# Graph attention with layer norm: three steps of four graphs a group, with scores and transposes in the same four PSUM banks

## The diff under test

A group now has three steps, one for each head chunk, and a step does that chunk for all four graphs. The scores of four graphs fill the four score banks whole. The transposes of the chunk before are written into the same four banks, one for each graph, once VectorE has read all scores of the step; the bank that the transposes had becomes a third projection bank. The ring of probabilities grows from 6 to 12 units. Only the first two q and k projections of the next group are done in this group; the other four are done in the next group's first step. The output projection of a group moves to the second and third step of the next one, and its normalisation to the one after that.

```diff
-    STEPS = UNITS // 2
+    STEPS = NC
-    A_RING, E_RING, PT_RING = 4, 6, 4
+    A_RING, E_RING, PT_RING = 4, 12, 4
-        ps_probsT = psum("ps_probsT", [P, HC * N])
-        ps_proj = [psum(f"ps_proj{i}", [P, 512]) for i in range(2)]
+        ps_proj = [psum(f"ps_proj{i}", [P, 512]) for i in range(3)]
+        QK_BANK = (0, 1, 0, 1, 2, 0)
+        V_BANK = (1, 2, 0, 1)
+        OUT_BANK = (2, 0, 1, 2)
...
             def body(g, prev2, prev, cur, nxt):     # ScalarE
                 for s in range(STEPS):
+                    w = chunk_of(g, s - 2, prev, cur)
+                    if w and s < 2:
+                        round_oT(*w, first=False)
+                    if cur:
+                        exp_unit(g, GB * s, prev)
+                        if s == 0:
+                            copy_qk(g, 2)
+                        exp_unit(g, GB * s + 1, prev)
+                        if s == 0:
+                            copy_qk(g, 3)
+                    if w and s == 2:
+                        round_oT(*w, first=not prev)
+                    if t := chunk_of(g, s - 1, prev, cur):
+                        for j in range(GB):
+                            copy_probs_T(t[0], GB * t[1] + j, ...)
+                    if cur:
+                        exp_unit(g, GB * s + 2, prev)
...
+                        exp_unit(g, GB * s + 3, prev)
...
             def body(g, prev2, prev, cur, nxt):     # VectorE
+                    if w and s < 2:
+                        low_oT(*w)
+                    if prev and cur and s == 2:
+                        residual(g - 1, 0, ps_proj[OUT_BANK[0]])
+                    if cur:
+                        for j in range(GB):
+                            minus_logits(g, GB * s + j)
+                    if cur and s == 1:
+                        v_copy(g, 0, prev)
+                        v_copy(g, 1, prev)
+                    if prev and cur and s == 2:
+                        residual(g - 1, 1, ps_proj[OUT_BANK[1]])
+                        residual(g - 1, 2, ps_proj[OUT_BANK[2]])
...
+                    if cur:
+                        absolute_max(g, GB * s + 2)
+                        scale_of_rows(g, GB * s + 2)
+                        absolute_max(g, GB * s + 3)
...
+                    if cur and s == 1:
+                        v_copy(g, 3, prev)
+                    if nxt and cur and s == 1:
+                        for kc in range(NC):
+                            round_xT(g + 1, kc)
+                    if cur:
+                        scale_of_rows(g, GB * s + 3)
...
+            def transposes(g, c):
+                for b in range(GB):
+                    u = GB * c + b
+                    pe.wait_ge(probs_scaled, at(g, UNITS, u))
+                    for h in range(HC):
+                        last = pe.transpose(ps_scores[b][:, h * N:(h + 1) * N], probs[:, u % E_RING, h], ident[:])
+                    last.then_inc(transposed, 1)
+            def values(g, c, very_first):
+                pe.wait_ge(probs_T_done, at(g, UNITS, GB * c + GB - 1))
+                if c == 0:
+                    pe.wait_ge(v_done, at(g, GB, GB - 1))
...
+            def first_half(g, s, prev2, prev):
+                if s == 0:
+                    pe.wait_ge(qk_copied, at(g, 2 * NC, 0))
+                    project_qk(g, 2)
+                    pe.wait_ge(qk_copied, at(g, 2 * NC, 1))
+                    project_qk(g, 3)
+                if s == 1:
...
+                    for b in range(3):
+                        pe.wait_ge(qk_copied, at(g, 2 * NC, 3 + b))
+                        project_v(g, b)
+                if s == 2 and prev:
+                    for b in (1, 2, 3):
+                        pe.wait_ge(*((v_done, at(g, GB, b + 1)) if b < 3 else (y_done, at(g - 1, GB, 0))))
+                        project_out(g - 1, b, ps_proj[OUT_BANK[b]])
+            def second_half(g, s, prev2, prev, nxt):
+                if s == 0:
+                    pe.wait_ge(qk_copied, at(g, 2 * NC, 2))
+                    project_qk(g, 4)
+                    pe.wait_ge(qk_copied, at(g, 2 * NC, 3))
+                    project_qk(g, 5)
+                if s == 1:
+                    pe.wait_ge(v_done, at(g, GB, 0))
+                    project_v(g, 3)
+                    if prev:
...
+                        project_out(g - 1, 0, ps_proj[OUT_BANK[0]])
+                if s == 2 and nxt:
+                    pe.wait_ge(*((y_done, at(g - 1, GB, 1)) if prev else (v_done, at(g, GB, 2))))
+                    project_qk(g + 1, 0)
+                    pe.wait_ge(*((y_done, at(g - 1, GB, 2)) if prev else (v_done, at(g, GB, 3))))
+                    project_qk(g + 1, 1)
...
                 for s in range(STEPS):              # TensorE
+                    if w := chunk_of(g, s - 2, prev, cur):
+                        values(*w, ...)
+                    if cur:
+                        scores(g, s, prev)
+                        first_half(g, s, prev2, prev)
+                        pe.wait_ge(logits_done, at(g, UNITS, GB * s + GB - 1))
+                    if t := chunk_of(g, s - 1, prev, cur):
+                        transposes(*t)
+                    if cur:
+                        second_half(g, s, prev2, prev, nxt)
```

More of the change, by code:

```diff
@@ L137, in pair_of, with known @@
             return (g, s) if cur else None
+        def known(g, value):
+            return isinstance(g, int) and g == value
         def bodies(engine, body):
[L140 to L155, removed]
+            body(-1, prev2=False, prev=False, cur=False, nxt=True)
+            body(0, prev2=False, prev=False, cur=True, nxt=True)
+            body(1, prev2=False, prev=True, cur=True, nxt=True)
+            with engine.Fori(2, GROUPS - 1) as g:
+                body(g, prev2=True, prev=True, cur=True, nxt=True)
+            body(GROUPS - 1, prev2=True, prev=True, cur=True, nxt=False)
+            body(GROUPS, prev2=True, prev=True, cur=False, nxt=False)
         block = ctx.enter_context(nc.Block())
@@ L194, in body @@
                     load_adj(g + 1)
+                if prev2:
+                    store(g - 2)
                 if cur:
@@ L237, in scale, with body @@
                                         ALU.mult).then_inc(probs_scaled, 1)
-            def body(g, prev, cur, nxt):
+            def body(g, prev2, prev, cur, nxt):
                 for s in range(STEPS):
+                    if prev and s == 0:
+                        for b in range(GB):
+                            add_bo(g - 1, b)
                     if nxt and cur and s == 2:
@@ L245, in body @@
                                                     ALU.subtract).then_inc(xT_lo_done, 1)
[L246 to L259, removed]
+                    for j in range(GB):
+                        if cur:
+                            scale(g, GB * s + j)
+                        if nxt and cur and s == 2 and j == 1:
+                            pool.wait_ge(adj_loaded, (g + 2) * 16)
+                            pool.wait_ge(logits_done, at(g, UNITS, UNITS - 1))
+                            for b in range(GB):
+                                negate_adj(g + 1, b)
+                        if prev and cur and s == 2 and j == 3:
+                            pool.wait_ge(var_eps_done, at(g - 1, 1, 0))
+                            nc.gpsimd.tensor_tensor(inv_std[:], var_eps[:], neg_half[:], ALU.pow).then_inc(inv_std_done, 1)
                 if prev and not cur:
@@ L286, in copy_qk, with round_oT, body @@
                 act.wait_ge(qk_product, at(g, 2 * NC, i))
-                if not (isinstance(g, int) and g == 0):
-                    act.wait_ge(scores_done, at(g - 1, STEPS, 2 * c + 1))
-                nc.scalar.copy((q_sb if is_q else k_sb)[:, c], qk_bank(g, i)[:]).then_inc(qk_copied, 1)
+                if not known(g, 0):
+                    act.wait_ge(scores_done, at(g - 1, STEPS, c))
+                nc.scalar.copy((q_sb if is_q else k_sb)[:, c], ps_proj[QK_BANK[i]][:]).then_inc(qk_copied, 1)
             def copy_probs_T(g, u, first):
                 act.wait_ge(transposed, at(g, UNITS, u))
[L294 to L305, removed]
+                if not first and u % GB == 0:
+                    act.wait_ge(values_done, at(g, STEPS, u // GB - 1))
+                nc.scalar.copy(probs_T[:, u % PT_RING].rearrange("p h n -> p (h n)"), ps_scores[u % GB][:]) \
+                    .then_inc(probs_T_done, 1)
+            def round_oT(g, c, first):
+                act.wait_ge(values_done, at(g, STEPS, c))
+                if c == 0 and not first:
+                    act.wait_ge(out_product, at(g - 1, GB, GB - 1))
+                nc.scalar.copy(oT_hi[:, c], ps_oT[:]).then_inc(oT_hi_done, 1)
+            def body(g, prev2, prev, cur, nxt):
                 if not cur and nxt:
@@ L309, in body @@
                 for s in range(STEPS):
[L310 to L314, removed]
-                    if cur:
[L316 to L322, removed]
-                    if cur:
```

(161 more changed lines are left out.)

131 lines of the change are left out of this document (25 added, 106 removed).

## The program it belongs to

```python
q = (x @ Wq.T).reshape(B, N, 12, 32); k = ...; v = (x @ Wv.T + bv).reshape(B, N, 12, 32)
a = einsum('bnhd,bmhd->bhnm', q, k) * 384 ** -0.5 + adj[:, None]
a = where(all(a == 0, axis=-1), -inf, a)     # such a row gives zeros
a = nan_to_num(softmax(a))
o = einsum('bhnm,bmhd->bnhd', a, v).reshape(B, N, 384)
y = x + o @ Wo.T + bo
out = (y - mean(y)) / sqrt(var(y) + 1e-5)
```

## Baseline

| | before |
|---|---|
| median of 3 runs | 678.83 us (678.66 to 679.28) |
| profiled execution: its own time, its span | 680.0 us, 678.2 us |
| granted TensorE clock over the span | 0.989 |
| busy: PE, PEld | 636.6 us (94%), 523.4 us (77%) |
| busy: DVE, ACT, POOL | 569.0 us (84%), 487.9 us (72%), 371.6 us (55%) |
| chain that ended last | PE 74%, DVE 14%, ACT 5%, issue 5% |

### Profiler output for the unedited kernel

The page is one execution under the profiler, slowest core; times in us unless marked ns, Lnnn a source line. Parts: engine busy times, 40 slices in busy tenths (PEclk is TensorE's granted clock), DMA queues, the critical chain, the costliest instruction groups (busy, mean ns, idle before and its releaser), DMA issues.

```text
span 678.2 us, 19793 instructions
## 1 busy us (share of the span) xinstructions
PE 636.6 (94%) x5856; PEld 523.4 (77%) x5856; DVE 569.0 (84%) x2603; ACT 487.9 (72%) x1922; POOL 371.6 (55%) x390
## 2 busy tenths in 40 slices
PE   5989999999999999999999999999999999999954
PEld 3858879687887978778787887978788797878843
DVE  5576888888888888889889898988988888888893
ACT  2578686776868677687777868678685867768770
POOL 2255474645657365574736647464565736556361
PEclk9989999999999999999999999999999999999987
DMA  8110103131201313111131310213130131311012
GB/s 276 58 48 17 34 19 105 46 108 46 91 22 42 108 46 108 46 52 56 46 108 46 108 45 19 90 46 108 46 102 13 40 108 46 108 46 48 6 52 85
DMA packets 29859, 44.93 MB, mean 66 GB/s; under 512 B 1168, under 2 KB 27536, under 8 KB 29840
## 3 DMA queue, kind: packets, MB, share of 16 engines
q1 hardware_dynamic: 29840, 44.70, 20.4%
HBM read 32.11 MB, written 12.58 MB: 66 GB/s over the span
## 4 chain that ended last, share of the span: by engine, by line
PE 74%; DVE 14%; ACT 5%; issue 5%; DMA 1%; POOL 0%; DVEq 0%; POOLq 0%; ACTq 0%
PE ps_proj L529 24%; PE ps_proj L539 15%; PE ps_probsT L575 10%; PE ps_scores L566 9%; PE ps_oT L589 8%; PE ps_proj L550 8%; DVE neg_logits L369 5%; DVE xT_hi L409 4%; ACT probs L280 3%; ACT k_sb L290 1%; DVE y L416 1%; DVE oT_lo L392 1%; DMA w_raw<-in_wvT 1%; DMA w_raw<-in_wkT 1%; DVE neg_max L369 1%
## 5 line engine op out<-in xcount | busy, mean ns | idle before, releaser
L236 POOL TENSOR_TENSOR probs<-probs,row_scale 128x512 f32<-128x512 f32 x192 | 204.8, 1067 | 262.8 <-DVE row_scale L387 261.1
L280 ACT ACTIVATE probs<-neg_logits,neg_max 128x128 f32<-128x128 f32 x768 | 299.4, 393 | 38.3 <-DVE neg_max L369 38.3
L369 DVE CUSTOM_DVE_ANT_0 neg_logits<-ps_scores,neg_adj 128x128 f32<-128x128 f32 x768 | 169.8, 285 | 0.3 <-PE ps_scores L566 0.3
L297 ACT COPY probs_T<-ps_probsT 128x512 f32<-128x512 f32 x192 | 110.5, 575 | 66.7 <-PE ps_probsT L575 66.4
L280 ACT ACTIVATION_READ_ACCUMULATOR probs<-neg_logits,neg_max 128x1 f32 x768 | 145.4, 189 | 0.0
L377 DVE TENSOR_REDUCE abs_max<-neg_logits 128x4 f32<-128x512 f32 x192 | 130.0, 677 | 0.0
L575 PE MATMUL ps_probsT<-ident,probs 128*128 128x128 f32 x768 | 121.2, 280 | 4.5 <-POOL probs L236 3.7
L575 PEld LDWEIGHTS ps_probsT<-ident,probs 128*128 128x128 f32 x768 | 88.1, 141 | 24.9 <-POOL probs L236 4.4
L392 DVE TENSOR_TENSOR oT_lo<-ps_oT,oT_hi 128x256 fp32r<-128x256 f32 x96 | 40.8, 425 | 54.7 <-PE ps_scores L566 33.6
L303 ACT CAST oT_hi<-ps_oT 128x256 fp32r<-128x256 f32 x96 | 35.5, 370 | 64.4 <-PE ps_oT L589 64.4
L566 PE MATMUL ps_scores<-k_sb,q_sb 32*128 32x128 f32 x1536 | 70.3, 297 | 0.7 <-ACT q_sb L290 0.7
(11 more groups left out here) (59 smaller groups left out, 1073.3 us busy)
## 6 DMA issues: line engine op xcount, KB each, us to landing
x_rows<-in_x SPq DMA_DIRECT2D x16, 768.0 KB, 4.5
xT_raw<-in_xT SPq DMA_DIRECT2D x15, 768.0 KB, 5.5
out<-y SPq DMA_DIRECT2D x15, 768.0 KB, 4.0
adj_raw<-in_adj SPq DMA_DIRECT2D x16, 256.0 KB, 5.6
xT_raw<-in_xT SPq DMA_DIRECT2D x3, 256.0 KB, 4.3
out<-y SPq DMA_DIRECT2D x2, 384.0 KB, 2.5
w_raw<-in_wkT SPq DMA_DIRECT2D x1, 576.0 KB, 4.0
w_raw<-in_wqT SPq DMA_DIRECT2D x1, 576.0 KB, 6.1
```

The costliest lines, as they stand in the source:

```text
L236: nc.gpsimd.tensor_tensor(e, e, row_scale[:, u % E_RING].unsqueeze(2).to_broadcast([P, HC, N]), ALU.mult).then_inc(probs_scaled, 1)
L280: last = nc.scalar.activation(probs[:, r, h], neg_logits[:, u % A_RING, h], ACT.Exp, scale=-1.0, bias=neg_max[:, r, h:h + 1], accum_out=ex ...
L297: nc.scalar.copy(probs_T[:, u % PT_RING].rearrange("p h n -> p (h n)"), ps_probsT[:]).then_inc(probs_T_done, 1)
L369: last = nc.vector.tensor_tensor_reduce(out=neg_logits[:, u % A_RING, h], in0=ps_scores[h][:, j * N:(j + 1) * N], in1=neg_adj[:, u % GB], ...
```

## Measured

New time over old: 0.9606, so faster.

| | before | after |
|---|---|---|
| median | 679.06 us (678.66 to 679.67, 4 runs) | 652.66 us (651.15 to 652.89, 4 runs) |
| ratio | | 0.9606, 95% interval 0.9589 to 0.9622 |
| profiled execution: its own time, its span | 680.0 us, 678.2 us | 652.67 us, 650.6 us |
| granted TensorE clock | 0.989 | 0.986 |
| busy: PE, DVE, ACT | 636.6, 569.0, 487.9 us | 608.5, 530.8, 470.9 us |

What follows compares the result with a forecast made beforehand. TensorE was taken to bound the loop, busy 39.28 of 40.18 us a group. From 678.8 us, 17 us went for about 14 shorter periods and 5 for the ends: 656.8, rounded to 657 us, range 642 to 678.

Steps and rivals of the forecast that it cites:

- TensorE bounds the loop: In one group of 40.18 us TensorE is busy 39.28, so only shorter or fewer TensorE slots, or removed gaps, can help.
- Switches would save about 1 us a group: On TensorE, 0.3 us of switching between kinds of matmul in each of six steps; three steps save about 1 us a group.
- The 0.70 us wait for a residual: TensorE's wait of 0.70 us for a residual can go, because a third projection bank is there.
- Some smaller waits: Some waits smaller than the residual's can go too, thanks to the third projection bank; no separate size given.
- A new wait of 0.8 us for the fourth copy of v: In the third step of a group the values wait about 0.8 us for the fourth copy of v.
- VectorE's reads would end 3.5 us behind the scores: Sixteen reads take 3.4 us, ending about 3.5 behind the scores; projections of 4.3 to 4.8 us hide this, 0.8 to spare.
- VectorE would keep up barely: VectorE's load by step is about 11.0, 11.7 and 12.4 us against 12.6, 12.2 and 13.1 on TensorE.
- The way to a slower kernel that was named: VectorE starts score reads late, transposes wait 1.2 us three times a group: 41.6 us a group, about 695 us; slower 0.18.
- The period: One group takes near 39.0 us, 1.2 us less in each of about 14 periods, or 17 us.
- The ends: First group shorter, last longer by nearly as much; coarser draining costs about 3 us, earlier starting gives some 8 back.

## Afterwards

### Why the prediction was near: the mechanism right, the switching undersized, the slack misplaced

The kernel got 26.4 us faster (679.06 to 652.66 us; 657 was forecast, range 642 to 678). The main cause is that TensorE, which bounds it, spends less time on changes between kinds of matmul when a step does four graphs instead of two. In the profiled executions 23.5 us of the gain lie in 14 groups and 4.0 us at the two ends. A group is 1.67 us shorter: a wait for a residual went (0.97 us), a wait for a copy of v came (0.83 us), and 1.53 us is the rest (39.21 to 37.68 us a group, with the first wait taken out of the kernel before and the second out of the changed one).

Of the 1.53 us, 1.06 are shorter values and scores, and a run shows their cause. With the values and scores of a step cut again into alternating halves, and all else left as changed, a group took 1.06 us more, beside a new wait of 0.27 us, and the kernel took 671.95 us. That is 17.9 us more than the 654.1 us that is estimated for the changed kernel on that chip, about 15 of them from the halves and the rest from the wait.

Point by point:

- TensorE bounds the loop: right. It is busy 37.59 of 38.51 us a group after the change, and when the bracketed wait of 0.83 us was removed, the group shrank by 0.83 us.
- Switches would save about 1 us a group, at 0.3 us a step: the mechanism was right, and the term was too small. The measured saving is about 1.4 us, read from the timelines of the two kernels without their large waits. Values and scores give 1.06 us (3.46 to 3.03 and 3.93 to 3.30 us), and projections next to another kind give about 0.8, while the transposes take 0.45 us more (4.60 to 5.05). The forecast had looked only at the projection pass behind transposes (0.78 against 0.70 us). In the values and scores one change of kind costs 0.17 us: 16 and 16 matmuls take 0.57 + 0.66 us, 32 and 32 take 1.01 + 1.11 us, and twice the first is 0.34 us more, for two changes more. The Trainium skill, "TensorEngine Tiling (Array Packing)", section Key Properties, says that changing the tiling mode, and not merely the tile, drains TensorE. The traces agree in that every change into or out of the scores (32 rows) and the values (32 columns) costs time. But a projection behind transposes, both 128 by 128, costs 0.08 us more as well, so the drain isn't the only cost, and no run here separates the two.
- The 0.70 us wait for a residual would go: right, and it was worth more, 0.97 us a group and 14.8 us in the kernel before, when reordering of VectorE alone removed it (680.93 to 666.18 us). It is no net gain of the change, though, as a new wait gives nearly all of it back.
- Some smaller waits would go, as there is a third projection bank: right in kind. The forecast of 38.0 us of TensorE work a group leaves about 0.5 us for them, though no figure was given. One is seen, a projection that waits for the copy of k (1.06 instead of 0.70 us from start to start); 0.2 us came back in front of the transposes.
- A new wait of 0.8 us for the fourth copy of v: right, 0.83 us.
- VectorE's reads would end 3.5 us behind the scores, with 0.8 us to spare before the transposes: wrong. It is 4.4 us, against projections that last 4.5, and in the first step nothing is left. The forecast had let the rounding of oT (0.6 us) run beside the scores, but in VectorE's program the wait for the scores stands ahead of it; VectorE idles 1.06 us and rounds then. The miss cost only about 0.2 us a group because the projections were that long: with 2.1 us of them moved behind the transposes the kernel took 691.79 us, against 680.93 us for the kernel before on the same chip.
- VectorE would keep up barely, 35 us of work a group: too pessimistic. It has 32.3 us of work and idles 1.0 to 1.4 us before each step's scores. The way to a slower kernel that was named, VectorE late by 1.2 us three times a group, needed that lag, and it did not come. Its 695 us was roughly added: 14 periods of 1.4 us give 698 us, or 693 with the 5 us for the ends.
- The period: 39.0 us forecast, 38.51 measured, so 14 groups gave 23.5 and not 17 us. The forecast is 38.0 us of work, 0.8 of wait and 0.2 without a named source; the measured one is 37.68 of work and 0.83 of wait. The ends: 8 us off the start and 3 us on the drain forecast, 7.2 and 3.2 measured.

What stays open: how the projections and the transposes changed was read from the traces alone. No run kept everything else and split only the transposes, or brought back only the wait for the copy of k. So up to 0.4 us of the 1.53 us a group may belong to the third bank and not to the changes of kind.

### What to carry to other kernels

When TensorE is busy for nearly all of a loop (39.28 of 40.18 us here), count how often it changes between shapes of matmul, and compare the start-to-start time of a short run with half of a long run: the difference is what coarser steps can give (here 1.23 against 1.06 us, six times a group). It has to be done for every kind, as the transposes here got slower in a long run. A bank that two uses share costs nothing only as long as enough independent work stands between them; measure that length from the producer's end to the last read, with the consumer engine's program order in hand, as a rounding placed behind a wait moves all that follows. And take a wait from start to start of its neighbours, not only from the bracket: a 0.70 us bracket was 0.97 us of period, though a bracket of 0.83 was 0.83.

### What the runs showed of the hardware that was not expected

VectorE's busy time fell by 38.2 us with hardly fewer instructions (2603 and 2555). By line, the roundings of x fell from 35.3 to 16.3 us, the normalisations from 49.4 to 39.3, and the subtractions that give the low part of oT, half as many of twice the size, from 40.8 to 33.0. Three roundings of x on VectorE, before (the first two fences: VectorE and GpSimd) and after (the third):

```profile
276.38 0.59 DVE L409 CAST xT_hi<-xT_raw 128x512 fp32r<-128x512 f32 x1
...
277.73 0.89 DVE L409 CAST xT_hi<-xT_raw 128x512 fp32r<-128x512 f32 x1
...
279.38 0.89 DVE L409 CAST xT_hi<-xT_raw 128x512 fp32r<-128x512 f32 x1
```

```profile
275.64 1.04 POOL L236 TENSOR_TENSOR probs<-probs,row_scale 128x512 f32<-128x512 f32 x1 [1.85 <-DVE row_scale L387]
277.05 1.28 POOL L244 TENSOR_TENSOR xT_lo<-xT_raw,xT_hi 128x512 fp32r<-128x512 f32 x1 [0.36 <-DVE xT_hi L409]
278.69 1.29 POOL L244 TENSOR_TENSOR xT_lo<-xT_raw,xT_hi 128x512 fp32r<-128x512 f32 x1 [0.36 <-DVE xT_hi L409]
```

```profile
308.71 1.09 DVE L412 CAST xT_hi<-xT_raw 128x512 fp32r<-128x512 f32 x3
```

Where GpSimd's subtraction runs, a rounding takes 0.89 us; in the changed kernel, where GpSimd is idle from 308.83 to 310.16 us, all three take 1.09 us. In the kernel before each of the three ends 0.29 us after the GpSimd operation inside which it began (276.97 and 276.68 us, 278.62 and 278.33, 280.27 and 279.98). The Trainium skill, "SBUF — State Buffer", section Who interferes with whom, says that a cast or a tensor_scalar on VectorE can take the ports it shares with GpSimd, and that the later one of the two then blocks. The trace agrees: the roundings came second, and they ended only after the GpSimd operation. The normalisations fell from 0.84 to 0.65 us each in the group shown; no run isolates why.

Sixteen transposes in a row take 1.66 to 1.72 us, 0.10 to 0.11 us each, while four of them between projections took 0.36 to 0.41 us. Their sixteen weight loads follow without a break:

```profile
290.02 1.73 PEld L572 LDWEIGHTS ps_scores<-ident,probs 128*128 128x128 f32 x16 [0.52 <-issue]
```

The Trainium skill, "TensorE: Matmul & The Clock Gate", section LDWEIGHTS, gives a weight load as its columns divided by 1.2, in ns, which is 107 ns for 128 columns. The long run agrees with one such load for each transpose, at 1.73 / 16 us or 108 ns, though the profile gives a single load 141 ns in the median, overlapping the next. That short runs hide part of the loads under the matmuls before them would fit the 0.45 us that the transposes lost, but no run isolated it.
